# Batch-norm column totals in column form, with reordered products behind them, in a two-layer graph kernel

### Which function is being tuned?

```python
# x: 10000 x 512; 5000 edges, sorted by dst
x = layernorm(x + gnn(x, edge_attr, coeffs, src, dst, path_indices))   # first layer
agg = segment_sum(x[src], dst)                                         # second layer
h = where(indeg > 0, agg, x)
h = relu(h @ W.T + b)
mean, var = h.mean(axis=0), h.var(axis=0)          # over all 10000 nodes, per column
h = (h - mean) * rsqrt(var + 1e-5) * gamma + beta
out = layernorm(x + h)
```

### Which lines change?

The square total and the sum total become columns at once: the 128x128 block of h (or its square) is the stationary operand and one column of ones streams through it, four blocks for each tile, with the sum kept in `p_tab[:, 0:8]`. This holds in the edge pass and behind it. A product with a zero row opens the sum and one closes it. Gamma and beta are loaded as columns by two DMAs of single elements, so nothing has to be turned. The four diagonals are made by one VectorE instruction. The x1 products of the first four output tiles move behind the products of factor and shift.

```diff
+        totals = [p_tab[:, k * KD:(k + 1) * KD] for k in range(2)]
+        scale_shift = WT[:, 0, 16 * KD:18 * KD].rearrange("p (k c) -> p k c", c=KD)
+        gamma_c, beta_c = scale_shift[:, 0, :], scale_shift[:, 1, :]
...
-            sp.dma_start(bn_rows[2], q_view(gamma, 0, [[D, 1], [1, D]])).then_inc(S["bn_loaded"], 16)
-            sp.dma_start(bn_rows[3], q_view(beta, 0, [[D, 1], [1, D]])).then_inc(S["bn_loaded"], 16)
+            for k, t in ((0, gamma), (1, beta)):
+                sp.dma_start(scale_shift[:, k, :], q_view(t, 0, [[1, P], [P, KD]]), allow_slow_non_contiguous=True
+                             ).then_inc(S["bn_loaded"], 16)
...
             def add_squares(t, j):
                 pe.wait_ge(S["sq_ready"], NT + t + 1)
-                pe.matmul(p_tab[:], ones[:], sq[:, (NT + j) % 2, :], start=isinstance(t, int) and t == 0, stop=False
-                          ).then_inc(S["sq_summed"], 1)
+                column_sums(1, sq[:, (NT + j) % 2, :]).then_inc(S["sq_summed"], 1)
+            def column_sums(k, rows):
+                for c in range(KD):
+                    mm = pe.matmul(totals[k][:, c:c + 1], rows[:, c * P:(c + 1) * P], ones[:, 0:1], start=False, stop=False)
+                return mm
+            def open_or_close(first):
+                return pe.matmul(p_tab[:, 0:2 * KD], ident0[0:1, :], ident0[0:1, 0:2 * KD], start=first, stop=not first)
+            open_or_close(True)
             pe.wait_ge(S["z_ready"], NT)
             edge_steps(pe, edge_sum, 0)
             for t in range(ET - 3, ET):
                 add_squares(t, t)
+            pe.wait_ge(S["acc2_ready"], NT)
+            column_sums(1, acc[:, 1, :])
             pe.wait_ge(S["acc_ready"], NT + ET)
-            pe.wait_ge(S["acc2_ready"], NT)
-            pe.matmul(p_misc[:], ones[:], acc[:, 0, :], start=True, stop=True).then_inc(S["totals_sum"], 1)
-            pe.matmul(p_tab[:], ones[:], acc[:, 1, :], start=False, stop=True).then_inc(S["totals_sum"], 1)
-            def turn(k):
...
-            turn(1).then_inc(S["totals_turned"], 1)
+            column_sums(0, acc[:, 0, :])
+            open_or_close(False).then_inc(S["totals_sum"], 1)
...
-            take_x1(0, 0)
-            take_x1(0, 1)
             pe.wait_ge(S["diagonal_ready"], 1)
             for c in range(KD):
                 mm = pe.matmul(p_misc[:, c * P:(c + 1) * P], ones[:], diagonal[:, c, :], start=True, stop=True)
             mm.then_inc(S["factor_rows"], 1)
-            take_x1(0, 2)
             pe.wait_ge(S["parts_ready"], 1)
...
             mm.then_inc(S["shift_rows"], 1)
-            take_x1(0, 3)
+            for j in range(4):
+                take_x1(0, j)
...
-            act.copy(bn_rows[0], p_misc[0:1, :]).then_inc(S["sum_total_out"], 1)
...
-            dve.tensor_copy(bn_rows[1], p_tab[0:1, :]).then_inc(S["square_total_out"], 1)
-            dve.wait_ge(S["totals_turned"], 1)
-            link(dve.tensor_scalar(WT[:, 0, 0:2 * KD], p_sum[0][:, 0:2 * KD], 1.0 / N, None, ALU.mult), "bn_step")
+            dve.wait_ge(S["bn_loaded"], 32)
+            dve.wait_ge(S["totals_sum"], 1)
+            link(dve.tensor_scalar(WT[:, 0, 0:2 * KD], p_tab[:, 0:2 * KD], 1.0 / N, None, ALU.mult), "bn_step")
...
-            for c in range(KD):
-                last = dve.tensor_scalar(diagonal[:, c, :], ident[:], factor[:, c:c + 1], None, ALU.mult)
-            last.then_inc(S["diagonal_ready"], 1)
+            dve.tensor_tensor(diagonal, ident[:].unsqueeze(1).broadcast_to([P, KD, P]),
+                              factor.unsqueeze(2).broadcast_to([P, KD, P]), ALU.mult).then_inc(S["diagonal_ready"], 1)
```

More of the change, by code:

```diff
@@ L166, in build @@
         shift3 = WT[0:3, 1, P:P + D // 2].bitcast(BF16)
-        bn_rows = [sq[0:1, 0, :], sq[0:1, 1, :], WT[0:1, 2, :], WT[0:1, 3, :]]
         sum_rows = [ring[:, 4, :], ring[:, 5, :]] + out_rows[0:2]
@@ L199, in build @@
         p_w = [p_misc, p_tab] + p_sum
-        gamma_c, beta_c = (p_sum[0][:, k * KD:(k + 1) * KD] for k in (2, 3))
+        totals = [p_tab[:, k * KD:(k + 1) * KD] for k in range(2)]
+        scale_shift = WT[:, 0, 16 * KD:18 * KD].rearrange("p (k c) -> p k c", c=KD)
+        gamma_c, beta_c = scale_shift[:, 0, :], scale_shift[:, 1, :]
         S = {n: sem(n) for n in (
@@ L209, in build @@
             "h_ready", "acc_ready", "sq_ready", "sq_summed", "acc2_ready", "totals_sum", "bn_step", "same_saved",
-            "first_same_back", "same_back", "W_lo_ready", "x1_lo_ready", "x1_lo_used", "sum_total_out",
-            "square_total_out", "totals_turned", "var_ready", "diagonal_ready", "factor_rows", "parts_ready",
+            "first_same_back", "same_back", "W_lo_ready", "x1_lo_ready", "x1_lo_used",
+            "var_ready", "diagonal_ready", "factor_rows", "parts_ready",
             "shift_rows", "shift_ready", "bn_loaded", "bn_root", "scaled", "res_ready", "nmr_ready", "o_ready",
@@ L818, in _ @@
             edge_steps(act, edge_acts, 2)
-            act.wait_ge(S["totals_sum"], 1)
-            act.copy(bn_rows[0], p_misc[0:1, :]).then_inc(S["sum_total_out"], 1)
             act.wait_ge(S["var_ready"], 1)
@@ L1084, in _ @@
             link(dve.memset(ones3, 1.0), "bn_step")
-            dve.wait_ge(S["totals_sum"], 2)
-            dve.tensor_copy(bn_rows[1], p_tab[0:1, :]).then_inc(S["square_total_out"], 1)
-            dve.wait_ge(S["totals_turned"], 1)
-            link(dve.tensor_scalar(WT[:, 0, 0:2 * KD], p_sum[0][:, 0:2 * KD], 1.0 / N, None, ALU.mult), "bn_step")
+            dve.wait_ge(S["bn_loaded"], 32)
+            dve.wait_ge(S["totals_sum"], 1)
+            link(dve.tensor_scalar(WT[:, 0, 0:2 * KD], p_tab[:, 0:2 * KD], 1.0 / N, None, ALU.mult), "bn_step")
             link(dve.tensor_tensor(var, mean, mean, ALU.mult), "bn_step")
```

### Where does the old version spend its time?

The page is one execution under the profiler, slowest core; times in us unless marked ns, Lnnn a source line. Parts: engine busy times, 40 slices in busy tenths (PEclk is TensorE's granted clock), DMA queues, the critical chain, the costliest instruction groups (busy, mean ns, idle before and its releaser), DMA issues.

```text
span 854.3 us, 14350 instructions
## 1 busy us (share of the span) xinstructions
PE 604.5 (71%) x2240; PEld 385.3 (45%) x2240; DVE 721.8 (84%) x1740; ACT 436.9 (51%) x976; POOL 369.5 (43%) x373
## 2 busy tenths in 40 slices
PE   0000650732705488999989999996799999999996
PEld 0000430622504366777767777774456543333332
DVE  4499999999994268999999999998577669899987
ACT  0500360441603456777766777775578625555555
POOL 3787777785402222222222232221455372455440
PEclk9999995875956889999999999999899989999998
DMA  7850681871712557676766666673798769999995
GB/s 265 291 163 10 178 282 34 262 231 21 229 62 75 191 206 237 238 246 244 249 233 234 245 242 242 244 244 135 231 278 275 248 205 305 306 315 308 312 312 202
DMA packets 96827, 188.64 MB, mean 221 GB/s; under 512 B 18042, under 2 KB 18248, under 8 KB 96398
## 3 DMA queue, kind: packets, MB, share of 16 engines
q1 hardware_dynamic: 59662, 112.15, 38.1%
q0 software_dynamic: 25856, 55.58, 22.5%
q10 hardware_dynamic: 11264, 20.49, 6.3%
HBM read 129.16 MB, written 83.78 MB: 249 GB/s over the span
## 4 chain that ended last, share of the span: by engine, by line
DVE 30%; issue 22%; DMA 13%; PE 13%; DVEq 12%; ACT 7%; POOL 1%; ACTq 1%; SPq 0%; POOLq 0%
DVE stat L995 10%; DVEq L962 6%; DVE arena L962 5%; DVE acc L1053 4%; ACT sq L792 4%; DMA ring<-sum,node_row 4%; DMA ring<-z_d,cols_i 3%; DVEq L970 3%; DMA ring<-in_x 3%; PE p_tab L621 3%; DVE arena L970 2%; DVE arena L1120 2%; PE p_z L551 2%; DMA sum<-ring 2%; PE p_t L551 2%
## 5 line engine op out<-in xcount | busy, mean ns | idle before, releaser
L436 POOL DMA_INDIRECT ring<-sum,node_row x79 | 81.7, 1034 | 216.6 <-DMA ring<-in_x 196.2
L962 DVE SCALAR_TENSOR_TENSOR arena<-arena 128x320 f32 x256 | 140.4, 549 | 19.0 <-DMA arena<-in_x,cols_i 14.8
L970 DVE TENSOR_TENSOR arena<-arena 128x320 f32 x256 | 124.6, 487 | 2.6 <-DVE arena L970 1.5
L603 PE MATMUL p_z<-W_lo,x_hi 128*128 128x512 f32 (+1 forms) x316 | 123.8, 392 | 0.0
L602 PE MATMUL p_z<-W_hi,x_hi 128*128 128x512 f32 (+1 forms) x316 | 123.7, 391 | 0.0
L436 POOL DMA_INDIRECT arena<-sum,node_row x79 | 78.8, 997 | 87.0 <-DVE arena L1120 61.6
L788 ACT ACTIVATE stdv<-mv,epsc 128x1 f32<-128x1 f32 (+1 forms) x158 | 46.5, 294 | 124.3 <-DVE mv L999 124.2
L599 PE MATMUL p_z<-W_hi,x_lo 128*128 128x512 f32 (+1 forms) x316 | 92.7, 416 | 19.4 <-DVE x_lo L1018 16.5
L551 PE MATMUL p_t<-arena,same 128*128 128x256 f32 x80 | 24.6, 437 | 115.3 <-ACT arena L707 87.6
L599 PEld LDWEIGHTS p_z<-W_hi,x_lo 128*128 128x128 f32 (+1 forms) x316 | 53.5, 189 | 41.9 <-issue 34.7
L551 PEld LDWEIGHTS p_t<-arena,same 128*128 128x128 f32 x80 | 16.9, 217 | 119.5 <-issue 88.7
(11 more groups left out here) (176 smaller groups left out, 1350.5 us busy)
## 6 DMA issues: line engine op xcount, KB each, us to landing
ring<-in_x SPq DMA_DIRECT2D x78, 256.0 KB, 2.7
x_d<-ring SPq DMA_DIRECT2D x78, 256.0 KB, 2.5
z_d<-arena SPq DMA_DIRECT2D x78, 256.0 KB, 2.0
ring<-x_d SPq DMA_DIRECT2D x78, 256.0 KB, 4.8
sum<-ring SPq DMA_DIRECT2D x60, 256.0 KB, 4.1
out<-xT ACTq DMA_DIRECT2D x26, 256.0 KB, 4.8
out<-WT ACTq DMA_DIRECT2D x26, 256.0 KB, 4.7
out<-acc ACTq DMA_DIRECT2D x26, 256.0 KB, 4.5
```

The source lines that it names most:

```text
L436: pool.indirect_dma_start(dest, None, table, bass.IndirectOffsetOnAxis(index[0:rows, at:at + 1], 0), **bounds).then_inc(done, 16)
L603: mm = pe.matmul(p_z[k][0:rows, :], x1_hi[:, k, c, 0:rows], W_lo[:, c, :], start=False, stop=(c == KD - 1))
L962: dve.scalar_tensor_tensor(prod[n % 4].rearrange("p (t s) -> p t s", s=EXT)[:, 0:size, :], part(x_src[k], src, size), coef[:, n:n + 1], pa ...
L970: dve.tensor_tensor(to, to, prod[n % 4].rearrange("p (t s) -> p t s", s=EXT)[:, 0:size, :], ALU.add).then_inc(S["path_step"], 1)
```

### How long did it take before?

| | us |
|---|---|
| time, median of 3 runs | 856.46 |
| the profiled execution's own time | 856.11 |
| its span | 854.3 |
| VectorE, TensorE, ScalarE, GpSimd busy | 721.8, 604.5, 436.9, 369.5 |
| edge pass on TensorE, about | 601 to 680 |
| first product with the factor (L661) ends, first scaling (L1120) starts | 691.38, 691.42 |
| first shift product (L680), first statistics of the output phase (L995) | 693.54, 695.02 |

### What happened to the run time?

New time over old: 1.070, so slower.

The changed kernel takes 913.84 us, the median of 4 runs (911.98 to 916.7), against 856.46 us before; the ratio is 1.070, 95% interval 1.067 to 1.073. It is slower by 57 us.

What follows compares the result with a forecast made beforehand. It took TensorE and the DMA queues to share the limit in the edge pass; +2.5 us (pass), +0.5 (column loads) and -2.5 (earlier output phase) summed to near nothing, so 857 us, range 851.5 to 869.

Steps and rivals of the forecast that it cites:

- The edge pass is shared by TensorE and the DMA queues: In the edge pass, waits for gathers hide some of at most 4.4 us added; 2.5 us taken.
- A one-column pass costs 0.12 us at full clock: In the edge pass, eight one-column passes cost 0.97 us a tile in place of 0.86, from 16 passes in 1.94 us.
- up to 4.4: Edge pass: most that the square total as eight one-column passes adds over 40 tiles, in us, before hiding in waits.
- The clock holds: In the edge pass, TensorE's granted clock was expected to hold despite one-column products, for a kernel time of 857 us.
- the other side: Edge pass loses the clock: 3.0 us a tile in place of 1.72, kernel clearly slower; chance of any slower result 0.40.
- If the clock falls: In the edge pass at clock 0.50, a tile takes 3.0 us in place of 1.72; kernel near 900 us.
- The 1.3 us: Edge pass: a tile's column sums if the clock is lost, from 16 passes in 2.67 us as it fell.
- Behind the pass the output phase starts 2 to 3 us earlier: Behind the edge pass, earlier mean and scaling, less about 3 us for moved x1 products; -2.5 us in the sum.
- not 4: Behind the edge pass, the mean, which started at 686.08 us, should start near 682.
- the scaling: Behind the edge pass, scaling starts about 5 us earlier, factor rows no longer behind 3.71 us of x1 products.
- the x1 products took: All four x1 products, now between the shift and the first residual, give back about 3 us.
- 24 one-column passes there: Behind the edge pass, three column sums of 24 passes, 2.9 us, with a closing product replace totals, copies and turning passes.

### Why was the prediction wrong?

The kernel got slower by 57 us because products that stream a single column did not hold TensorE's clock. With the column sums in every tile, that is a mix of eight one-column passes and four passes of 256 columns, the granted clock stood at 0.50 (1.2 GHz) from about 612 us to the end of the pass, and a tile took 3.42 us where it had taken 1.72. The forecast was 857 us, no change, with the clock at 1.00.

- *The edge pass is shared by TensorE and the DMA queues, so a few tenths on TensorE partly hide.* Borne out where the clock held: with the wide product added beside the column sums a tile took 2.62 us in place of 1.72, by estimate 36 us more over 40 tiles, and the kernel took some 28 us more than before (885.04 against 857.09 us). At half the clock a tile is 1.70 us longer, far more than the waits for gathers can hide: they vanish from the chain and TensorE sets the pace throughout.
- *A one-column pass costs 0.12 us at full clock, 0.97 us for the eight of a tile, in place of 0.86.* The 0.97 is near the 0.95 us that the timeline shows at 1.00. But that figure contains the overlap with the next row, and 0.86 us, from the chain, does not: the timeline of the kernel before shows the wide product with 1.02 us. At full clock a tile with column sums took about 1.76 us against 1.72, so the added cost was some 1.6 us over 40 tiles and not up to 4.4.
- *The clock holds, although one-column products alone had lost it, because in another stretch TensorE busy for 2.42 of 5 us kept 1.00.* This is the step that failed. In that other stretch every product streamed 256 columns, and there the clock did hold, from 95 to 119 us, with TensorE busy for 16.11 of 24 us and waits of up to 2.09 us. Its busy share told nothing of products that stream one column. In the changed kernel the clock was 1.00 from about 605 to 611 us and fell in an idle stretch of 2.35 us; yet with the wide product put back an idle stretch of 2.40 us left it at 1.00, so what that wait added to the first fall stays open. With a burst of five wide products put into the pass it came back, the mix ran at 1.00 for some 11 us, and it fell again with no wait over 0.30 us. The better evidence stood in the profile before, and the prediction gave it to the other side: some 24 one-column passes, back to back and shown as busy, were followed by a fall to 0.50.
- *If the clock falls, a tile takes 1.72 us for its products and 1.3 us for its sums, and the kernel ends near 900 us.* The right mechanism, named as the way to the other side but held too unlikely, and priced too low. On the chain the products took 1.92 us and the sums 1.50 us. The 1.3 us came from one-column passes during which the clock was only falling.
- *Behind the pass the output phase starts 2 to 3 us earlier.* Missed, in the changed kernel in its sign as well: the stretch from the last relu to the first statistics got 3.1 us longer, since the one-column passes behind the pass and the closing product ran at the low clock and all four x1 products stood behind the shift. With 128 columns streamed, where the pass kept the full clock, the same stretch was 17.2 us against 17.7 before: the mean came about 1.9 us earlier (not 4) and the scaling another 1.0 us, and the x1 products took 2.4 us of it back. Two wider closing products are in that 17.2 us. The prediction counted 24 one-column passes there; the timeline of the changed kernel has 16 behind the squares of the last four tiles, in 3.55 us at the low clock.

Rows of the kernel before on which this rests: two windows (length, PE busy and instructions, granted clock, DMA share, GB/s), then the timeline.

```profile
95.00:119.00 24.00, 16.11 (x65) 1.00 0.91 299
681.00:684.00 3.00, 3.00 (x24) 1.00 0.95 293
```

```profile
117.89 1.10 PE L561 MATMUL p_z<-ring,ident 128*128 128x256 f32 x4 [2.09 <-DMA ring<-in_x,cols_i]
...
618.72 1.02 PE L621 MATMUL p_tab<-sq,ones 128*128 128x512 f32 x2
```

That the loss lies in the form of the square total is shown by one run: with the wide product put back there and the rest of the change kept, the kernel took 855.4 us, the time of before. That it acts through the clock, and not through the loads or the number of products, is shown from three sides. With the same loads of data but 128 columns streamed, the clock stayed at 1.00 and the kernel took 859.63 us. With the wide product added beside the one-column products, more work, the clock stayed at 1.00 and the kernel took 885.04 us, 29 us less than without it. And in the kernel with the burst the very same mix took about 1.76 us a tile at 1.00 and 3.41 us at 0.50. How many columns are enough stays open: no run streamed a number between 1 and 128.

The two levels of the clock in this trace are 0.50 and 1.00. The Trainium skill, "TensorE: Matmul & The Clock Gate", section "Part 1: The HAM clock gate (the "warmup" mystery)", says that a hardware monitor sets the gate by how busy TensorE has recently been, and that the idle state is 1.2 GHz. The lower level here agrees with that figure. The busy share that a profile prints is another thing: here it was 10.00 of 10 us, window after window, at 0.50.

### What carries over to other kernels?

Before narrowing products on an engine whose clock depends on its work, look in the trace for a stretch of that narrow form and for what the clock did behind it; that wide products kept the clock at a low busy share proves nothing for narrow ones. Price such a change at both clock levels, and price the neighbours too: on the chain the untouched products lost more (1.06 us a tile) than the changed ones (0.64 us). Where the column form is wanted, stream more columns and read one: 128 equal columns cost 1.05 us a tile in the timeline against 0.95 for one at full clock, and kept the clock. That kernel, at 859.63 us, was still no faster than before (ratio 1.005).

### What did the runs show of the hardware?

- A TensorE that the records show as busy without a gap can sit at 0.50: from 615 to 740 us, with loads shown as busy for about 89% of the time (8.92 of 10 us in a window of the pass).
- Adding 40 products of 512 columns, whose results nobody reads, took 29 us off the changed kernel (885.04 us against 913.84).
- Eight passes that load 128x128 f32 and stream one column are shown with 0.95 us at a granted clock of 1.00 and with 1.71 us at 0.50. The records of the loads get longer too: the mean load of these sums is 192 ns before the clock falls, from 605.5 to 610.5 us, and 334 ns at 0.50, from 615 to 735 us.
- With products of 256 and 512 columns the clock stayed at 1.00 through idle stretches of 2.09 us (kernel before) and 2.40 us (wide product put back).
- Five wide products put into the pass began at 666.11 us at a clock of 0.50; it stood at 0.50 to 670 us and at 0.96 from 670 to 672 us.
